# Two passes of expert tiles, and a router split differently between the engines

**Profile.** One profiled execution on the slowest core, in us unless ns is written; L12 is line 12 of the kernel. 1 busy time (PEld: TensorE's weight loads), 2 busy tenths in 40 slices (PEclk: granted clock), 3 DMA queues, 4 the chain that ended last, 5 costly groups with the idle time before them and its releaser, 6 DMA issues.

```text
span 1095.6 us, 19747 instructions
## 1 busy us (share of the span) xinstructions
PE 893.5 (82%) x6130; PEld 666.3 (61%) x6130; DVE 837.8 (76%) x1978; ACT 620.9 (57%) x1759; POOL 583.8 (53%) x566
## 2 busy tenths in 40 slices
PE   2459879799889988899889998999899698942993
PEld 1347647666666666676667676667666576631662
DVE  3248857999789878998899789978898679743562
ACT  1237646576566656675668556756666556601550
POOL 1337664476536744575467547645675447421255
PEclk9579899999989999999989999999899899965997
DMA  4486655624373246424733473347334642222420
GB/s 151 114 233 194 184 173 136 153 49 98 102 162 75 71 108 161 96 69 102 179 77 88 96 182 79 84 100 166 92 76 99 154 101 59 86 69 73 109 83 28
DMA packets 67127, 123.58 MB, mean 113 GB/s; under 512 B 14210, under 2 KB 24708, under 8 KB 65744
## 3 DMA queue, kind: packets, MB, share of 16 engines
q1 hardware_dynamic: 59936, 87.32, 32.1%
q10 hardware_dynamic: 1152, 16.78, 7.0%
q0 software_dynamic: 5936, 18.22, 4.8%
HBM read 30.65 MB, written 20.83 MB: 47 GB/s over the span
## 4 chain that ended last, share of the span: by engine, by line
PE 35%; DVE 18%; SPq 13%; DMA 12%; issue 10%; POOL 8%; ACT 3%; POOLq 0%; DVEq 0%; ACTq 0%
DMA r_swap<-r_sin 6%; SPq L569 5%; PE bank L792 5%; PE bank L779 5%; PE bank L764 3%; PE bank L932 3%; DVE negm L1164 3%; PE bank L765 3%; PE bank L802 2%; POOL rot L651 2%; SPq L588 2%; PE bank L723 2%; DMA klo<-row_l 2%; DVE row_out L1327 2%; SPq L589 2%
## 5 line engine op out<-in xcount | busy, mean ns | idle before, releaser
L1007 ACT ACTIVATE p_area<-bank,negm 128x128 f32<-128x128 f32 (+3 forms) x512 | 270.5, 529 | 176.4 <-DVE negm L1164 174.1
L764 PE MATMUL bank<-kh,qs 128*128 128x128 f32 (+3 forms) x512 | 206.5, 403 | 98.7 <-ACT p_area L1007 41.4
L1164 DVE TENSOR_REDUCE negm<-bank 128x1 f32<-128x128 f32 (+3 forms) x512 | 237.3, 477 | 53.8 <-PE bank L766 51.8
L1019 ACT ACTIVATE pt<-bank 128x384 f32<-128x384 f32 (+1 forms) x384 | 201.9, 526 | 95.2 <-PE bank L779 93.8
L779 PE MATMUL bank<-c_all,p_area 128*128 128x128 f32 x1280 | 211.9, 282 | 2.0 <-ACT pt L1019 2.0
L764 PEld LDWEIGHTS bank<-kh,qs 128*128 128x128 f32 x512 | 101.1, 197 | 135.3 <-ACT p_area L1007 72.5
L651 POOL TENSOR_TENSOR rot<-rot,r_swap 128x512 f32<-128x512 f32 x80 | 106.4, 1330 | 140.9 <-DMA r_swap<-r_sin 139.3
L765 PE MATMUL bank<-klo,qs 128*128 128x128 f32 (+3 forms) x512 | 169.7, 331 | 0.0
L669 POOL COPY rden_q<-rden 128x256 f32<-128x256 f32 x128 | 59.0, 461 | 194.9 <-DVE rden L1169 193.1
L792 PE MATMUL bank<-pt,v 128*64 128x512 f32 (+3 forms) x1024 | 152.0, 439 | 1.3 <-ACT v L989 1.3
L779 PEld LDWEIGHTS bank<-c_all,p_area 128*128 128x128 f32 x1280 | 145.5, 146 | 9.8 <-ACT pt L1019 3.3
(11 more groups left out here) (212 smaller groups left out, 1633.4 us busy)
## 6 DMA issues: line engine op xcount, KB each, us to landing
r_swap<-r_sin SPq DMA_DIRECT2D x320, 64.0 KB, 2.0
qs<-row_h SPq DMA_DIRECT2D x128, 128.0 KB, 2.3
qs<-row_l SPq DMA_DIRECT2D x128, 128.0 KB, 2.4
lin_area<-v_rows ACTq DMA_DIRECT2D x8, 2048.0 KB, 13.5
sorted_rows<-empty_row POOLq DMA_DIRECT2D x15, 774.0 KB, 5.7
kh<-row_h SPq DMA_DIRECT2D x64, 128.0 KB, 2.4
klo<-row_l SPq DMA_DIRECT2D x64, 128.0 KB, 2.4
p_area<-sorted_rows SPq DMA_DIRECT2D x29, 129.0 KB, 2.1
```

What stands on the lines that cost most here:

```text
L764: nc.tensor.matmul(bk[:, 0:w], tile(qs[:, n % NQ, :], qt), kh[:, n // G, 0:w], start=True, stop=False)
L1007: nc.scalar.activation(prob[:, n % NH, QOFF[qt]:QOFF[qt] + w], score_bank[scored(b, rel, n, qt)][:, 0:w], ACT.Exp, bias=negm[:, n % NH, qt ...
L1019: nc.scalar.activation(pt[:, n % NH, POFF[js[0]]:POFF[js[0]] + w], turn_bank[(n * 3 + piece) % 2][:, 0:w], ACT.Copy).then_inc(s_p, 1)
L1164: v.tensor_reduce(negm[:, n % NH, qt:qt + 1], score_bank[scored(b, rel, n, qt)][:, 0:(qt + 1) * P], AX.X, ALU.max, negate=True).then_inc(s ...
```

**Starting point.**

| | before |
|---|---|
| median of three | 1093.89 us (1090.7 to 1105.36) |
| profiled execution | 1097.44 us, span 1095.6 us |
| TensorE matmul busy (PE) | 893.5 us, 82% of the span |
| VectorE busy (DVE) | 837.8 us, 76% |
| ScalarE busy (ACT) | 620.9 us, 57% |
| GpSimd busy (POOL) | 583.8 us, 53% |
| mean granted TensorE clock | 0.933 of full speed |

**Computes.**

```python
xn = _layernorm(x)
x = x + _L0_attn_ref(xn, ...) + _L0_ffn_ref(xn, ...)
# _L0_ffn_ref: D = 128, HQ = 16, HKV = 4, E = 8, TOPK = 2, HID = 256, cap = n * 0.125
h = x + _attention(_rmsnorm(x, g1), wq, wk, wv, wo)
return h + _moe(_rmsnorm(h, g2), router_w, router_b, w1, w2, w3)
# _moe, on all n = 4096 tokens
logits = xf @ router_w + router_b
vals, idx = jax.lax.top_k(logits, TOPK)
scores = jax.nn.softmax(vals, axis=-1)
oh = jax.nn.one_hot(idx, E, dtype=jnp.float32)
pos = jnp.cumsum(jnp.cumsum(oh, axis=0), axis=1).astype(jnp.int32)
emask = oh * (pos < cap)
tmask = jnp.sum(emask, axis=-1)
assign = jnp.einsum('tke,e->tk', emask, jnp.arange(E)).astype(jnp.int32)
m = jnp.max(assign, axis=-1)                       # one expert for each token
# ff of expert e: gelu(xf @ w2e * (xf @ w1e)) @ w3e
y = y_all[m, jnp.arange(n)]
slot = jnp.where(tmask[..., None] > 0, y[:, None, :], xf[:, None, :])
out = jnp.einsum('tkD,tk->tD', slot, scores)
```

**Patch.** The number of tiles falls from 40 to 39. At the end of the eighth body the counts after seven batches name up to 20 tiles that are already full; these are loaded and worked on as rounds 0 to 4, placed in the last body's order before the steps H1S, HG, PC, RA and SC. The other 19 follow as rounds 5 to 9 once the eighth batch is counted. In every body the running sums (G3, P3) go from VectorE to GpSimd, H1R becomes a scaling on ScalarE and a product on GpSimd (HG), P2 has fewer steps, and the side steps stand in new places between the heads. The expert rounds use three banks in turn for the factors, in place of four.

```diff
-NS = -(-(B * NT + E - 1) // SG) * SG
-NG = NS // SG
+NS = B * NT + E - 1
+NG = -(-NS // SG)
+EARLY = 5
+NE = EARLY * SG
...
-    put(2, 3, ("VP", 0, 0), ("H1", -1, 0))
-    put(3, 3, ("EE", 0, 1), ("H1R", -1, 0))
-    put(6, 4, ("G3", -1, 0))
-    put(7, 6, ("DX", -1, 0))
-    put(12, 7, ("P3", -1, 0))
-    put(13, 4, ("RA", -1, 0))
-    put(14, 3, ("R2", -1, 0))
-    put(15, 5, ("SC", -1, 0))
+    put(2, 2, ("K", 0, 1), ("H1S", -1, 0))
+    put(3, 7, ("LA", 0, 1), ("H1R", -1, 0), ("Q", 0, 5), ("WO", 0, 0))
+    put(4, 6, ("HG", -1, 0))
+    put(5, 3, ("XF", -1, 0))
+    put(7, 3, ("G3", -1, 0))
+    put(11, 6, ("P3", -1, 0))
+    put(12, 2, ("DX", -1, 0))
+    put(12, 5, ("RA", -1, 0))
+    put(14, 4, ("R2", -1, 0), ("Q", 1, 3))
+    put(15, 3, ("SC", -1, 0), ("QH", 1, 2))
...
+        def rounds(which, kind):
+
+            if which != B:
+                return ()
+            return {"H1S": (-1,), "HG": (0,), "PC": (1,), "RA": (2,), "SC": (3, 4, 5, 6)}.get(kind, ())
+
...
+            sp.wait_ge(s_expert, 1)
+            for i in range(EARLY):
+                at_ = fetch(i)
+                if i == 0:
+                    sp.wait_ge(s_scat, 16 * (B - 1) * NT)
+                if i < NH:
+                    sp.wait_ge(s_tr, 3 * (HQ * B - NH + 1 + i))
+                else:
+                    sp.wait_ge(s_wo, HQ // 2 * B - 1)
+                    sp.dma_start(wdown[:, :, :, :], w_down.rearrange("e (c p) n -> p e c n", p=P)).then_inc(s_wexp, 16)
+                    sp.wait_ge(s_wo, HQ // 2 * B)
+                load(i, at_)
+            sp.wait_ge(s_expert, 2)
+            for i in range(EARLY, NG):
+                at_ = fetch(i)
+                if i == EARLY:
+                    sp.wait_ge(s_scat, 16 * B * NT)
+                load(i, at_)
 
             sp.wait_ge(s_first, 16 * (NS - held))
...
+                    if kind == "G3":
+
+                        pool.wait_ge(s_top, at("top", "G2", rel, 0))
+                        if b + rel > 0:
+                            pool.wait_ge(s_share, b + rel)
+                        nc.gpsimd.tensor_tensor(tk[:, 0, :, 0], mx[:, 1, :], mx[:, 0, :], ALU.subtract).then_inc(s_dif, 1)
+                        nc.gpsimd.tensor_copy(ohc[:, 0], carry[:, :, :])
+                        link(nc.gpsimd.tensor_tensor(ohc[:, 1], carry[:, :, :], oh[:, 0], ALU.add))
+                        for n in range(2, NT):
+                            link(nc.gpsimd.tensor_tensor(ohc[:, n], ohc[:, n - 1], oh[:, n - 1], ALU.add))
+                        nc.gpsimd.tensor_tensor(carry[:, :, :], ohc[:, NT - 1], oh[:, NT - 1], ALU.add).then_inc(s_oh, 1)
+                        pool.wait_ge(s_oh, at("oh", "G3", rel, 0))
+                    if kind == "P3":
+
+                        pool.wait_ge(s_chosen, at("chosen", "P2", rel, 0))
+                        nc.gpsimd.tensor_copy(pickc[:, 0], pcarry[:, :])
+                        link(nc.gpsimd.tensor_tensor(pickc[:, 1], pcarry[:, :], pick[:, 0], ALU.add))
+                        for n in range(2, NT):
+                            link(nc.gpsimd.tensor_tensor(pickc[:, n], pickc[:, n - 1], pick[:, n - 1], ALU.add))
+                        nc.gpsimd.tensor_tensor(pcarry[:, :], pickc[:, NT - 1], pick[:, NT - 1], ALU.add).then_inc(s_pick, 1)
+                        pool.wait_ge(s_pick, at("pick", "P3", rel, 0))
+                    if kind == "HG":
+
+                        pool.wait_ge(s_scaled, at("scaled", "H1R", rel, 0))
+                        nc.gpsimd.tensor_tensor(xf, xf, row("g2").unsqueeze(1).to_broadcast([P, NT, D]), ALU.mult).then_inc(s_xf, 1)
...
+            def expert_round(i, first, end):
+                for pair in range(2):
+                    if first <= i < end:
+                        for k in range(2 * pair, min(2 * pair + 2, size(i))):
+                            factor(i, k)
+                    if first < i <= end:
+                        turn_hidden(i - 1, pair)
+                if i + 1 < end:
+                    turn_tokens(i + 1)
+                if first <= i - 2 < end:
+                    outputs(i - 2)
...
+                    for early in rounds(which, kind):
+                        if early < 0:
+                            pe.wait_ge(s_wexp, 32)
+                            turn_tokens(0)
+                        else:
+                            expert_round(early, 0, EARLY)
...
-            pe.wait_ge(s_pick, B)
-            nc.tensor.matmul(bank[0][:, 0:E], const("ones"), pcarry[:, :], start=True, stop=True).then_inc(s_tot, 1)
-
-            pe.wait_ge(s_act_end, 1)
-            pe.wait_ge(s_expert, 1)
-            pe.wait_ge(s_wexp, 32)
...
+            turn_tokens(EARLY)
+            for i in range(EARLY, NG + 2):
+                expert_round(i, EARLY, NG)
...
+                    elif kind == "H1R":
+
+                        if b + rel > 0:
+                            act.wait_ge(s_scat, 16 * NT * (b + rel))
+                        act.wait_ge(s_rstd, at("rstd", "H1S", rel, 0))
+                        for n in range(NT):
+                            last = nc.scalar.activation(xf[:, n, :], h1[:, n, :], ACT.Copy, scale=st[:, 7, n:n + 1])
+                        last.then_inc(s_scaled, 1)
...
+            def name_tiles(link, late):
+
+                a, n = (NE, NS - NE) if late else (0, NE)
+                count, full, upto, base, taken = (total[:, late, q] for q in range(5))
+                ef = expert_f[:, :, a:a + n]
+                c3 = cmp[:, :].rearrange("p (e k) -> p e k", e=E)
+                link(v.tensor_tensor(c3, bcast(count, B * NT), const("steps").unsqueeze(1).to_broadcast([P, E, B * NT]), ALU.is_gt))
+                link(v.tensor_reduce(full, c3, AX.X, ALU.add))
+                left = full
+                if late:
+                    link(v.tensor_tensor(taken, full, total[:, 0, 4], ALU.subtract))
+                    left = taken
+                link(v.tensor_tensor_scan(upto, const("ones")[:, 0:E], left, 0.0, ALU.mult, ALU.add))
+                link(v.scalar_tensor_tensor(base, const("region"), 1.0 / P, upto, ALU.mult, ALU.subtract))
+                link(v.tensor_tensor(base, base, full, ALU.add))
+                c3 = cmp[:, 0:n * E].rearrange("p (t e) -> p t e", e=E)
+                tiles = const("tiles")[:, 0:n]
+                link(v.tensor_tensor(c3, bcast(tiles, E), upto.unsqueeze(1).to_broadcast([P, n, E]), ALU.is_ge))
+                link(v.tensor_reduce(ef[:, 0], c3, AX.X, ALU.add))
+                v.tensor_scalar(expert[:, a:a + n], ef[:, 0], float(E - 1), None, ALU.min)
+                link(v.tensor_tensor(c3, bcast(ef[:, 0], E), const("iota").unsqueeze(1).to_broadcast([P, n, E]), ALU.is_equal))
+                link(v.tensor_tensor(c3, c3, base.unsqueeze(1).to_broadcast([P, n, E]), ALU.mult))
+                link(v.tensor_reduce(ef[:, 1], c3, AX.X, ALU.add))
+                link(v.tensor_scalar(ef[:, 2], ef[:, 0], float(E), float(2 * SPARE), ALU.is_ge, ALU.mult))
+                link(v.tensor_tensor(ef[:, 1], ef[:, 1], ef[:, 2], ALU.add))
+                link(v.tensor_tensor(ef[:, 1], ef[:, 1], tiles, ALU.add))
+                v.tensor_scalar(source[:, a:a + n], ef[:, 1], float(SPARE), None, ALU.min).then_inc(s_expert, 1)
+                dve.wait_ge(s_expert, late + 1)
+                if not late:
+                    link(v.tensor_tensor(taken, upto, full, ALU.subtract))
+                    link(v.tensor_scalar(taken, taken, -1.0, float(NE), ALU.mult, ALU.add))
+                    link(v.tensor_scalar(taken, taken, 0.0, None, ALU.max))
+                    link(v.tensor_tensor(taken, taken, full, ALU.min))
...
-                    elif kind == "H1R":
-                        if b + rel > 0:
-                            dve.wait_ge(s_scat, 16 * NT * (b + rel))
-                        dve.wait_ge(s_rstd, at("rstd", "H1S", rel, i))
-                        for n in range(NT):
-                            last = v.scalar_tensor_tensor(xf[:, n, :], h1[:, n, :], st[:, 7, n:n + 1], row("g2"),
-                                                          ALU.mult, ALU.mult)
-                        last.then_inc(s_xf, 1)
-                        own = (s_xf, at("xf", *step))
...
-                    elif kind == "G3":
-                        v.tensor_copy(ohc[:, 0], carry[:, :, :])
-                        link(v.tensor_tensor(ohc[:, 1], carry[:, :, :], oh[:, 0], ALU.add))
-                        for n in range(2, NT):
-                            link(v.tensor_tensor(ohc[:, n], ohc[:, n - 1], oh[:, n - 1], ALU.add))
-                        v.tensor_tensor(carry[:, :, :], ohc[:, NT - 1], oh[:, NT - 1], ALU.add).then_inc(s_oh, 1)
-                        v.tensor_tensor(tk[:, 0, :, 0], mx[:, 1, :], mx[:, 0, :], ALU.subtract).then_inc(s_dif, 1)
...
-                        for k in range(2):
-                            last = v.tensor_tensor(emi[:, :, k, :], em[:, :, k, :], iota, ALU.mult)
-                        link(last)
```

(138 more changed lines are left out.)

339 lines of the change are left out of this document (112 added, 227 removed), and 4 rows, old and new, of the table COUNTED.

**Predicted.** At the end a chain, not an engine, was taken as the limit; in the bodies TensorE, which VectorE reaches through ScalarE. 1094 - 12 - 2 - 8 = 1072, taken as 1073 us, 1053 to 1093 in 8 of 10 cases.

**After the run.** Slower: a run takes 3.0% more time than it did.

The changed kernel took 1130.81 us (median of four, 1124.65 to 1137.18) against 1097.72 us for the kernel before (four executions): a ratio of 1.030, 95% interval 1.020 to 1.040. It is slower.

A forecast was written before the change was run, and what follows sets the result against it.

The forecast's parts named there:

- 14 us won at the end: After the last body: 12 us from early rounds in TensorE's idle stretch, plus 1.6 us (summed as 2) for the fortieth tile.
- 8 us in the bodies: In the bodies: about 1 us a batch, a quarter of the time taken off VectorE, reaches the time; 8 us in all.
- The early rounds fill the idle stretch: At the end: five rounds, 33 us, start once the seventh batch's scatter lands, about 974 us; about 30 us idle lie open.
- 12 us won at the end: At the end: of about 30 us open, 12 us won, since rounds ahead of router steps delay the eighth router.
- the fortieth tile: In the expert rounds: one tile fewer wins 1.6 us, a quarter of a round.
- Naming the late tiles costs some 5 us: At the end, before the late rounds: naming the late tiles adds some 5 us.
- A quarter of 4.5 us a batch comes off the bodies: In the bodies: about 4.5 us a batch leave VectorE (H1R 1.15, sums about 3); a quarter, about 1 us, reaches the time.
- The new places may give or take as much as 8 us: In the bodies: the side steps' new places may give or take as much as the 8 us won there.
- The strongest way to the other side: In the bodies: new places and slower GpSimd sums hold TensorE up 3 us a batch, 24 us in all: 1104 us.

The follow-up runs named there:

- both other kernels with the old table: Changed kernel with the table of places of the kernel before, 1129.56 us; the same with XF, LG, G2 later and down weights first, 1102.67 us.

**Why the prediction was wrong.**

The prediction was 1073 us, faster, with 14 us won at the end and 8 us in the bodies. Measured were 1130.81 us: 12.3 us lost at the end and 20.5 us up to it.

**Main cause in the bodies: the statistics of the next input were placed ahead of a load that the sync queue issued late.** The waits of TensorE over four bodies of the changed kernel begin with

```profile
PE bank L921 <- DVE r_m L1421: 27.5, 4, 7.0
```

TensorE waited there for VectorE, which waited for that load; the four bodies are 19.7 us longer (470.12 for 450.48 us). The load was ready to be issued at about 531 us and went out at 537.57, behind row copies that waited for GpSimd. The new table of places had put these copies ahead of the load; before, they stood behind it. In a kernel that otherwise kept this wait, with the 2 MB load of the values moved and the down weights loaded first, issuing the input's load ahead of the rows took 43.5 us away (1153.54 to 1110.04 us).

It is not the only wait of its kind, and the two do not add up. With the statistics moved to head 1 alone, the kernel stayed at 1134.47 us, since one of the copies that swap row halves, issued just behind that 2 MB load, then held GpSimd and cost TensorE about 6 us in each body. With the statistics later and that load at head 2 the kernel fell by 14.7 us against the statistics later alone (1116.62 to 1101.88 us, down weights first in both).

**Main cause at the end: the down weights were loaded behind sixteen tile loads.** These are the weights of the experts' output product. TensorE stood for 24.94 us until they came. With their load issued first and nothing else changed the kernel took 1116.78 us, 14.0 us less, and its end, from the last residual sum on, took 123.9 us in place of 140.5. Three moves together, this one, the statistics and the 2 MB load, undid all but 0.2% of the loss (ratio 1.002, 0.999 to 1.004).

Now the steps of the prediction.

- *The early rounds fill the idle stretch.* The failed step is that they could start when the seventh batch's scatter had landed, about 974 us, 7 us behind the last residual sum (967.4 us). They started 24.8 us behind it (1012.7 for 987.9 us). The prediction did not ask in what order the queue issues what a round needs, and so had no term for a wait of 24.94 us. With the weights' load first the first round starts 7.9 us behind the sum (994.66 for 986.8 us), close to the forecast.
- *12 us won at the end, the router being delayed by the rounds ahead of it.* The mechanism is right and its size was too high. In the kernel with the three moves, free of the wait for weights, the end took 122.9 us against 128.2: 5.3 us won, with the fortieth tile in it. The windows (length, busy time of TensorE, its weight loads, VectorE, ScalarE and GpSimd, clock, DMA) show where the rest went; first those of that kernel, the early rounds with the router and the late rounds, then all rounds of the kernel before:

```profile
984.00:1044.00 60.00, 43.15 (x196) 28.10 (x197) 30.44 (x100) 22.39 (x54) 19.50 (x29) 0.83 0.30 84
1044.00:1086.00 42.00, 33.69 (x179) 22.39 (x178) 19.59 (x49) 16.05 (x43) 19.64 (x21) 1.00 0.17 49
```

```profile
1005.50:1080.00 74.50, 68.71 (x360) 46.78 (x360) 39.11 (x97) 35.69 (x91) 31.83 (x33) 0.97 0.33 90
```

Nineteen late tiles take 42 us (TensorE busy for 33.69), where forty took 74.5 (68.71). So 32.5 us are saved there. But from the last residual sum to the first late turn 67.2 us pass (977.5 to 1044.7), where the first turn of all stood 38.1 us behind it before. So 29 us of the 32.5 are given back; the rest of the 5.3 us lies behind the rounds. Of the 60 us in the early stretch TensorE is busy for 43.15, at a clock of 0.83: it still waits, now with rounds and router in one order. Which of the two costs how much was not taken apart.
- *Naming the late tiles costs some 5 us.* Right: in the timeline of that kernel

```profile
1019.71 0.42 DVE L1241 TENSOR_TENSOR empty_row<-total,c_all 128x256 f32<-128x256 f32 x1
...
1023.96 0.26 DVE L1261 TENSOR_SCALAR source<-expert_f 128x19 int32<-128x19 f32 x1
...
1024.82 2.07 PE L810 MATMUL bank<-lin_area,xg 128*128 x2 [5.84 <-DVE r_m L1209]
```

VectorE works on the names from 1019.71 to 1024.22 us, 4.5 us, and TensorE stands for 5.84 us with a round half done.
- *A quarter of 4.5 us a batch comes off the bodies.* This did not show either. Four bodies of the changed kernel, and of the kernel before:

```profile
400.23:870.35 470.12, 406.41 (x2885) 302.36 (x2883) 376.13 (x861) 294.18 (x848) 291.47 (x300) 0.96 0.44 104
```

```profile
390.38:840.86 450.48, 404.94 (x2884) 304.71 (x2885) 396.89 (x929) 291.26 (x833) 266.12 (x252) 0.98 0.46 109
```

VectorE was relieved (376.13 us busy for 396.89, 5.2 us a body), but with most of both stalls taken away the body took 113.9 us against 112.6. The old places with the new division and a later turn of the router's rows gave 113.9 us as well. So in neither table did the relief shorten a body. What keeps these bodies 1.3 us above the old ones was not isolated: each figure is one profiled execution, in the first kernel TensorE still waited 13.1 us in four bodies behind a held swap, and in the second it was busy for 412.41 us in place of 404.94, at a clock of 0.96 in place of 0.98.
- *The new places may give or take as much as 8 us.* This is the step that failed in the bodies; the term was mis-sized: up to the last residual sum the kernel lost 20.5 us, and by the end of the four bodies measured it had lost 29.5 us. The range was built on a sum of engine times, and what a place costs is set by waits for transfers. That only 20.5 us were left is luck as far as the argument goes: the kernel before had a stop of TensorE of 9.04 us in its last body, inferred from landing times to be for row copies issued behind the 2 MB load, which the new places happen to avoid; both other kernels with the old table had one of 9.4 us there.
- *The strongest way to the other side: new places and slower sums on GpSimd hold TensorE up by 3 us a batch, 1104 us.* The places did, and by more: 4.9 us a body. The sums did not. Those of step G3 took 1.4 us in the timeline of the changed kernel (1028.69 to 1030.09 us), and no wait of TensorE for them stands among its waits over the bodies. What GpSimd held up was the queue, through the rows that it made behind four scatters.

**What to carry to other kernels.**

When steps are moved in a kernel whose engines and queues all keep their order, follow every load that a moved step waits for back to its issue, and ask what stands ahead of it in that queue and what that waits for. A saving in engine time on an engine that waits elsewhere should not be counted in the sum before a trace shows that it reaches the time; here 5.2 us a body off VectorE did not. And when a wait is removed without gain, look for the next one at the same depth in the same body before calling the first harmless: here one alone gave nothing and two gave 14.9 us (1116.78 to 1101.88 us). Where small copies run beside a big load, look on which side of the big load's issue each small copy falls.

**What the runs showed of the hardware.**

- Sixteen tile loads of 129 KB, with addresses read at run time, followed one another at 0.92 us on the sync queue (14.79 us in all; the issuing instruction itself took 0.33 us in the median). Row copies of 128 KB with fixed addresses stood 0.64 us apart (535.64 to 536.28 us in the same trace).
- A small copy on one queue that was issued 0.3 to 1.0 us behind a 2 MB load on another landed within 1.6 us of that load: after 10.9 to 11.5 us for 64 KB in four kernels, where the three copies ahead of the load took 2.0 us, and after 12.7 and 12.4 us for 128 KB in the kernel before, where the two ahead took 2.2 and 2.4. The load itself took 12.7 to 13.4 us. Copies of 64 KB issued 3.2 to 5.1 us behind such a load in the kernel before took 8.7 to 9.5 us. So the side of the big load's issue on which a copy fell decided 9 to 10 us of its time.
- The mean granted clock was 0.57 of full speed over 24 us in which TensorE did nothing, between its levels of 1.2 and 2.4 GHz. In the bodies it was 0.52 behind a stop of 6.88 us, and sixteen products took 4.44 us for 2.37 us.
